# First attention of a two-layer transformer: output products of two units in one PSUM bank, scaled latent probabilities, merged first score tiles, negated maxima

## The chip, the cores and the metric

The kernel runs on the 8 cores of one Trainium2 chip, one program for all, without communication between them. The time is that of the slowest core for one execution on the device, in microseconds (us). Engines are named as in the profile: PE is TensorE (PEld its weight loads), DVE is VectorE, ACT is ScalarE, POOL is GpSimd, SP issues the transfers.

## The reference, cut to what matters

Two transformer layers follow each other. The change is in the attention of the first, which attends twice with the same queries, once to keys and values of 8 groups of 4 heads and once to latent keys and values of each of the 32 heads:

```python
q = (x @ w_q).reshape(bsz, q_len, H, HD).transpose(0, 2, 1, 3)      # H = 32, HD = 128
k = (x @ w_k) ...; v = (x @ w_v) ...                                # 8 groups
lq = x @ w_lq
lk = (lq @ w_lk) ...; lv = (x @ w_lv) ...                           # 32 heads
q, k, lk = rope(q), rope(k), rope(lk)
attn = causal_attn(q, repeat(k), repeat(v), SCALE)                  # softmax(q k^T * SCALE) v
lat = causal_attn(q, lk, lv, SCALE)
return attn @ w_o + lat @ w_lo
```

A batch has 512 tokens of width 512; the first layer's attention is computed for all 512 on every core.

## The kernel before, in words

The stage is `latent_attention`. Every product of 32-bit numbers is made of three matmuls on a high and a low part (`mm3`, lines 59 to 64, so most matmuls of the profile have the lines L62 to L64). The high part is a copy by ScalarE, the low part a subtraction: GpSimd makes it for the weights (L469) and for keys and queries (L490), VectorE for the rest.

The work is 64 units: unit u = 2h is head h's own attention, u = 2h + 1 its latent one. Tokens stand in four tiles of 128, tile i sees (i + 1) x 128 keys. The stage runs in steps; in step s every engine goes through a fixed list, so each engine's queue is an order written out by hand:

- TensorE: scores of unit s (four tiles), transposes of unit s - 1 (10 blocks, in three pieces through `ps_t`), output products of unit s - 3 (`out_product`, four token tiles, through the two banks of `ps_x`), probabilities times values of unit s - 2 (`output`), and then the projections that `items(s)` names: q of a head in even steps, lk of a head in odd steps, vT, v, lv and k of a group in steps 0, 1, 2 and 5 of each eight. `ps_x` is used in turn by output products and projections: an item waits until the one two places before it is out of its bank.
- VectorE: mask and row maximum of each score tile (`maxima`, L673), the negated and scaled maxima of a unit (L680), accumulation of the output products, times the inverse of the unit's sum (L715), low parts (L690, L697), inverse sums (L685), and the projections out of PSUM: for a rope item the product with the cosine (L623), which waits for ScalarE's swap.
- ScalarE: exponentials (L551), high parts, the split of weights that have landed (`split_pieces`, L524), and for rope items the swap of the two halves (L531, L532).
- GpSimd, for each step in this order:

```python
for item in turning:                      # rope items of the step
    rotated(item)                         # waits for ScalarE's swap; sine product L481, sum L484
meanwhile = 0 if len(turning) > 1 else 1
for piece in found[:meanwhile]:
    split_low(piece)                      # L469
for item in turning[:1]:
    rope_low(item)                        # L490, waits for ScalarE's high part
for piece in found[meanwhile:]:
    split_low(piece)
```

`piece_steps[s]` is the list `found`: the weights that are split in step s. wo(u), the output weights of unit u, stands at step u, q(h) at step 2h - 4. Four slots hold wo, six slots of a ring hold what lands.

Of the kernel before, what the change touches and what calls it, by code (L numbers as in the profile page):

```python
# [24 lines left out]
P = 128  # L25
# [6 lines left out]
HD = 128  # L32
# [19 lines left out]
SCORE_ORDER = (2, 0, 3, 1)  # L52
SCORE_AT = [0, 128, 384, 768]
# [166 lines left out]
def latent_attention(nc, a, ident, modT, gates, hT, acc, x, ps_wide, ring, norm, next_norm, prefetch):  # L220
# [10 lines left out]
    LAG = 3  # L231
    DIRECT = 4
    FIRST_STEP = -2
    STEPS = range(FIRST_STEP, U + LAG)
    WS, QS = 4, 4
# [3 lines left out]
    AHEAD = 2  # L239

# [10 lines left out]
    def items(s):  # L251
# [17 lines left out]
        if s == FIRST_STEP or (s + 3) % UB == 0 and 0 < (s + 3) // UB < GROUPS:  # L269
            found.append(("k", (s + 3) // UB, 0))  # L270
        return found


    order = [("lq", 0, 0)]
    for s in STEPS:
        order += [("wo", s - LAG, t) for t in range(TB) if 0 <= s - LAG < U] + items(s)
# [29 lines left out]
    with Scope(nc, "a0") as sc:  # L306
# [6 lines left out]
        kT, v, qT = sc.split("kT", [P, S]), sc.split("v", [P, TB, HD]), sc.split("qT", [P, 2, S])  # L313
        lkT, lv = sc.split("lkT", [P, S]), sc.split("lv", [P, TB, GH * HD])
# [7 lines left out]
        oT = sc.split("oT", [P, 2, S])  # L322
        mx, neg = (sc.sb(n, [P, 2, TB]) for n in ("mx", "neg"))
        total, inv = (sc.sb(n, [P, 4, TB]) for n in ("total", "inv"))
        silu_c = sc.sb("silu_c", [P, 2, D])
        gate, gate_sign = sc.sb("gate", [P, NC]), sc.sb("gate_sign", [P, NC])
        ps_s, ps_o = ps_wide[:, 0:3], ps_wide[:, 3]
        ps_t = sc.ps("ps_t", [P, 2, 512])
# [7 lines left out]
        (hi_step, split_done, swap_done, sin_done, rot_done, rope_lo, rope_hi, plain_hi, scored, masked, neg_done, exp_done,  # L336
# [3 lines left out]
                "masked", "neg_done", "exp_done", "inv_done", "pT_done", "pT_hi", "pT_lo", "o_done", "o_hi", "o_lo",  # L340
# [1566 lines left out]
```

## Time and profile before

| | |
|---|---|
| median of 3 runs | 1135.9 us (1126.67 to 1224.77) |
| profiled execution | 1124.36 us |
| its span, slowest core | 1122.1 us (cores 1114.8 to 1122.1) |
| mean granted TensorE clock of the cores | 0.973 to 0.978 |
| busy, share of the span | PE 93%, PEld 78%, DVE 73%, ACT 60%, POOL 59% |
| first attention | about 27 to 802 us of the span |

The profile is that of the slowest core, in one execution; about 2 us of the 1124.36 lie outside the span. A matmul's shown duration overlaps the next one's: the distance of two starts is its cost. The granted clock is given as a share of 2.4 GHz; its other level is 1.2 GHz, shown as 0.50.

### The profile page before, as it was taken

The numbers are of one execution on the slowest core, as the hardware profiler recorded it, in microseconds if no ns is written. First come the engines' busy times: TensorE is split into PE (matmuls) and PEld (weight loads), VectorE is DVE, ScalarE is ACT, GpSimd is POOL, SyncE is SP. The second block draws the span as 40 slices with busy tenths as digits, with TensorE's granted clock in tenths as the row PEclk, the third lists the DMA queues.
The fourth block names the chain that finished last, engine by engine and source line by source line (L and its number), as shares of the span: only waits on it lengthen the run. The fifth ranks groups of instructions, "written<-read, shape, count | busy, mean of one in ns | idle before, by whom it ended". The sixth has DMA issues, their size and how long they took to land. (4 is left out here: it accounts for less than half of the span.)

```text
span 1122.1 us, 17603 instructions; the slowest of 8 cores (1114.8 to 1122.1 us)
## 1 busy us (share of the span) xinstructions
PE 1041.7 (93%) x5437; PEld 874.1 (78%) x5437; DVE 816.5 (73%) x1828; ACT 670.8 (60%) x1550; POOL 657.0 (59%) x511
## 2 busy tenths in 40 slices
PE   3989999999989999999998999999888878999987
PEld 2778888888878888888887888888666666888765
DVE  5358877877887887888688677868859754555557
ACT  4557755765755675576475566746367226667454
POOL 3656845764664585467467556737366507686353
PEclk8999999999999999999999999999998899999989
DMA  9211422242141223213221212211142025665561
GB/s 248 64 29 57 96 65 76 56 115 66 39 122 39 76 66 105 66 50 111 76 57 57 57 39 57 67 40 37 38 133 76 19 75 143 158 160 151 149 191 56
DMA packets 76810, 94.86 MB, mean 85 GB/s; under 512 B 5712, under 2 KB 40528, under 8 KB 76720
## 3 DMA queue, kind: packets, MB, share of 16 engines
q1 hardware_dynamic: 76720, 93.75, 30.0%
q8 instruction: 45, 0.74, 0.3%
q14 instruction: 45, 0.37, 0.1%
HBM read 93.21 MB, written 0.26 MB: 83 GB/s over the span
## 5 line engine op out<-in xcount | busy, mean ns | idle before, releaser
L551 ACT ACTIVATE a_prob<-a_prob,a_neg 128x384 f32<-128x384 f32 (+3 forms) x256 | 141.4, 555 | 174.5 <-DVE a_neg L680 174.5
L481 POOL TENSOR_TENSOR a_rope<-a_rope,a_sin 128x512 f32<-128x512 f32 x72 | 92.8, 1289 | 213.0 <-ACT a_rope L532 213.0
L715 DVE SCALAR_TENSOR_TENSOR all_acc<-a_ps_x,a_inv,all_acc 128x512 f32<-128x512 f32 x236 | 176.4, 747 | 21.1 <-PE a_ps_x L64 3.0
L673 DVE CUSTOM_DVE_ANT_0 a_prob<-wide_ps_wide,a_mask 128x384 f32<-128x384 f32 (+3 forms) x256 | 112.6, 485 | 47.1 <-PE wide_ps_wide L64 47.0
L62 PE MATMUL a_ps_x<-a_wo_lo,a_oT_hi 128*128 128x512 f32 x256 | 112.2, 438 | 13.2 <-DVE a_rope L623 8.9
L697 DVE TENSOR_TENSOR a_pT_lo<-a_ps_t,a_pT_hi 128x384 fp32r<-128x384 f32 (+1 forms) x192 | 109.1, 596 | 11.2 <-ACT a_pT_hi L560 5.6
L484 POOL TENSOR_TENSOR a_rope<-a_rope 128x512 f32<-128x512 f32 x72 | 94.4, 1311 | 13.8 <-DVE a_rope L623 3.1
L64 PE MATMUL a_ps_x<-a_wo_hi,a_oT_hi 128*128 128x512 f32 x256 | 100.6, 393 | 0.0
L63 PE MATMUL a_ps_x<-a_wo_hi,a_oT_lo 128*128 128x512 f32 x256 | 100.4, 392 | 0.0
L469 POOL TENSOR_TENSOR a_wo_lo<-wide_ring,a_wo_hi 128x512 fp32r<-128x512 f32 x65 | 84.5, 1300 | 24.4 <-ACT a_wo_hi L524 24.4
L843 PE MATMUL a_ps_t<-all_ident,a_prob 128*128 128x128 f32 x640 | 91.1, 273 | 3.4 <-DVE a_pT_lo L697 3.4
L560 ACT ACTIVATE a_pT_hi<-a_ps_t 128x384 fp32r<-128x384 f32 (+1 forms) x192 | 91.7, 512 | 1.2 <-PE a_ps_t L843 1.1
L843 PEld LDWEIGHTS a_ps_t<-all_ident,a_prob 128*128 128x128 f32 x640 | 75.0, 141 | 12.2 <-issue 3.8
L531 ACT ACTIVATE a_rope<-a_ps_x 64x512 f32<-64x512 f32 x72 | 42.8, 595 | 53.1 <-PE a_ps_x L64 52.0
L62 PEld LDWEIGHTS a_ps_x<-a_wo_lo,a_oT_hi 128*128 128x128 f32 x256 | 48.5, 189 | 29.3 <-issue 22.5
L623 DVE TENSOR_TENSOR a_rope<-a_ps_x,a_cos 128x512 f32<-128x512 f32 x72 | 49.6, 688 | 29.2 <-ACT a_rope L532 29.2
L971 POOL TENSOR_TENSOR moe_w_lo<-wide_ring,moe_w_hi 128x512 fp32r<-128x512 f32 x24 | 34.6, 1464 | 46.3 <-ACT moe_w_hi L994 46.3
L490 POOL TENSOR_TENSOR a_lkT_lo<-a_rope,a_lkT_hi 128x512 fp32r<-128x512 f32 x32 | 41.2, 1289 | 31.2 <-ACT a_lkT_hi L540 31.2
L64 PEld LDWEIGHTS a_ps_x<-a_wo_hi,a_oT_hi 128*128 128x128 f32 x256 | 48.2, 188 | 11.4
L62 PE MATMUL wide_ps_wide<-a_kT_lo,a_qT_hi 128*128 128x384 f32 (+3 forms) x160 | 53.7, 335 | 3.4 <-DVE a_qT_lo L1437 3.4
L490 POOL TENSOR_TENSOR a_qT_lo<-a_rope,a_qT_hi 128x512 fp32r<-128x512 f32 x32 | 41.2, 1288 | 25.6 <-ACT a_qT_hi L540 25.6
L634 DVE TENSOR_TENSOR a_lv_lo<-a_ps_x,a_lv_hi 128x512 fp32r<-128x512 f32 x32 | 22.0, 692 | 46.6 <-ACT a_lv_hi L543 46.6
(355 smaller groups left out, 3304.2 us busy)
## 6 DMA issues: line engine op xcount, KB each, us to landing
wide_ring<-in_L_attn_w_q SPq DMA_DIRECT2D x64, 256.0 KB, 3.4
wide_ring<-in_L_attn_w_o SPq DMA_DIRECT2D x64, 256.0 KB, 2.7
all_x<-in_L_wmod SPq DMA_DIRECT2D x11, 1024.0 KB, 6.4
wide_ring<-in_L_attn_w_lv SPq DMA_DIRECT2D x32, 256.0 KB, 3.1
wide_ring<-in_L_attn_w_lo SPq DMA_DIRECT2D x32, 256.0 KB, 2.7
wide_ring<-in_L_ffn_w SPq DMA_DIRECT2D x24, 256.0 KB, 3.0
wide_ring<-in_L_attn_w_k SPq DMA_DIRECT2D x16, 256.0 KB, 2.9
wide_ring<-in_L_attn_w_v SPq DMA_DIRECT2D x16, 256.0 KB, 3.1
```

Of the source, the lines that this page charges most:

```text
L62: pe.matmul(out, ah, bl, start=start, stop=False, skip_group_check=True)
L63: pe.matmul(out, al, bh, start=False, stop=False, skip_group_check=True)
L64: return pe.matmul(out, ah, bh, start=False, stop=stop, skip_group_check=True)
L469: pool.tensor_tensor(lo, raw[:, n % RAW, :], hi.bitcast(F32), ALU.subtract).then_inc(split_done, 1)
L481: pool.tensor_tensor(swapped[:, n % 2], swapped[:, n % 2], k["sin"][:], ALU.mult).then_inc(sin_done, 1)
L484: pool.tensor_tensor(turned[:, n % 2], turned[:, n % 2], swapped[:, n % 2], ALU.add).then_inc(rot_done, 1)
L551: act.activation(row, row, ACT.Exp, bias=neg[:, u % 2, i:i + 1], scale=SCALE, accum_out=total[:, u % 4, i:i + 1]).then_inc(exp_done, 1)
L560: act.activation(pT.hi[:, part], ps_t[:, (3 * u + pc) % 2, 0:part.stop - part.start], ACT.Copy).then_inc(pT_hi, 1)
L673: dve.tensor_tensor_reduce(prob[:, u % 2, SCORE_AT[i]:SCORE_AT[i] + (i + 1) * P], ps_s[:, bank, at:at + (i + 1) * P], k["mask"][:, S - (i ...
L697: dve.tensor_tensor(pT.lo[:, part], ps_t[:, (3 * u + pc) % 2, 0:part.stop - part.start], pT.hi[:, part].bitcast(F32), ALU.subtract).then_i ...
L715: dve.scalar_tensor_tensor(total_to[:, t, :], bank_of(item), inv[:, u % 4, t:t + 1], total_to[:, t, :], ALU.mult, ALU.add).then_inc(bank_f ...
L843: last = pe.transpose(ps_t[:, n % 2, at:at + P], prob[:, u % 2, SCORE_AT[i] + j * P:SCORE_AT[i] + (j + 1) * P], ident[:])
```

## The change

The output products of a head's two units add up in one bank (`out_product(h, t)`, six matmuls) and are accumulated once, with the inverse of the own unit's sum. For that the latent probabilities are scaled by the ratio of the own to the latent sum: VectorE makes the ratio (`inverse`), ScalarE scales the four tiles (`scale_latent`), and the latent unit's transposes wait for that. The tile of 128 keys of both units is one score tile of 2 x 128 columns in the own unit's step, written to the bank of the 256-column tile; in the latent unit's step the 256-column tile waits until the merged tile's latent half is masked. The maxima come out negated and scaled, and the exponentials wait for each tile alone. Around this the lists move: q is projected in odd steps and lk in even ones, wo(u) is split at step u + 2, a head's output products are made in steps 2h + 4 and 2h + 5, two token tiles each, the spread of a gate goes from VectorE to ScalarE, and one filler of matmuls at step 0 is gone. GpSimd's list is as before.

```diff
+UNIT_BANK = [(2, 256), (2, 0), (1, 0), (0, 0)]
+UNIT_ORDER = (2, 1, 0, 3)
...
-    LAG = 3
+    LAG = 4
     DIRECT = 4
-    FIRST_STEP = -2
-    STEPS = range(FIRST_STEP, U + LAG)
-    WS, QS = 4, 4
+    FIRST_STEP = -3
+    STEPS = range(FIRST_STEP, U + 3)
+    WS, QS, OS = 4, 3, 3
...
-        g, step = (0, s - FIRST_STEP) if s < UB else divmod(s, UB)
-        if step == 0:
+        g, step = divmod(s, UB) if s >= UB else (0, None)
+        if step == 0 or s == FIRST_STEP:
             found.append(("vT", g, 0))
-        if step == 1:
+        if step == 1 or s == FIRST_STEP + 1:
             found.append(("v", g, 0))
         if step in (1, 2):
             found += [("lv", g, 2 * (step - 1) + t) for t in range(2)]
+        elif step is None:
+            found += [("lv", 0, t) for t in {-1: (0, 1), 0: (2,), 1: (3,)}.get(s, ())]
+        if (s + 3) % K == 0 and (s + 3) // K < HEADS:
+            found.append(("q", (s + 3) // K, 0))
         if (s + 2) % K == 0 and (s + 2) // K < HEADS:
-            found.append(("q", (s + 2) // K, 0))
-        if (s + 2) % K and (s + 1) // K < HEADS:
-            found.append(("lk", (s + 1) // K, 0))
-        if s == FIRST_STEP or (s + 3) % UB == 0 and 0 < (s + 3) // UB < GROUPS:
+            found.append(("lk", (s + 2) // K, 0))
+        if (s + 3) % UB == 0 and (s + 3) // UB < GROUPS:
             found.append(("k", (s + 3) // UB, 0))
         return found
 
+    def products(s):
+
+        h, second = divmod(s - LAG, K)
+        if not 0 <= h < HEADS:
+            return []
+        if h == HEADS - 1:
+            return [] if second else [(h, t) for t in range(TB)]
+        return [(h, 2 * second + t) for t in range(2)]
...
-        piece_steps[s - 2].append(("lk", g, 0))
+        piece_steps[s - 3].append(("lk", g, 0))
     for h in range(1, HEADS):
-        piece_steps[max(K * h - 4, FIRST_STEP)].append(("q", h, 0))
+        piece_steps[max(K * h - 5, FIRST_STEP)].append(("q", h, 0))
     for u in range(U):
-        piece_steps[u].append(("wo", u, 0))
+        piece_steps[min(u + 2, U)].append(("wo", u, 0))
...
+        def scored_by(u):
+
+            return (K * TB - 1) * (u // K) + TB * (u % K)
...
-                act.wait_ge(neg_done, u + 1)
                 for i in tiles:
+                    act.wait_ge(masked, TB * u + (0, 2, 1, 3).index(i) + 1 if u % K else TB * u + UNIT_ORDER.index(i) + 1)
                     row = prob[:, u % 2, SCORE_AT[i]:SCORE_AT[i] + (i + 1) * P]
-                    act.activation(row, row, ACT.Exp, bias=neg[:, u % 2, i:i + 1], scale=SCALE,
+                    act.activation(row, row, ACT.Exp, bias=neg[:, u % 2, i:i + 1], scale=-1.0,
                                    accum_out=total[:, u % 4, i:i + 1]).then_inc(exp_done, 1)
...
+                if u >= OS:
+                    act.wait_ge(proj_done, use["wo", (u - OS) // K, TB - 1])
+                act.activation(oT.hi[:, u % OS, :], ps_o, ACT.Copy).then_inc(o_hi, 1)
...
+            def scale_latent(u):
+
+                if not exists(u) or u % K == 0:
+                    return
+                act.wait_ge(ratio_done, u // K + 1)
+                for i in range(TB):
+                    row = prob[:, u % 2, SCORE_AT[i]:SCORE_AT[i] + (i + 1) * P]
+                    act.activation(row, row, ACT.Copy, scale=ratio[:, u // K % 2, i:i + 1]).then_inc(scaled, 1)
+
+            def spread_gate(item):
+
+                n = 1 + GATE_ITEMS.index(item[1])
+                act.wait_ge(gate_step, 4 * n)
+                for m in range(NC):
+                    act.activation(gate_rows[:, m], k["mask"][:, 0:P], ACT.Identity, bias=gate[:, m:m + 1]).then_inc(gate_ready, 1)
...
                 split_pieces(s)
+                scale_latent(s)
                 for item in items(s):
                     if is_rope(item) and not alone:
                         swap(item)
...
+                    second = u % K
+                    i = ((0, 2, 1, 3) if second else UNIT_ORDER)[n]
+                    bank, at = UNIT_BANK[i]
+                    at += P if second and i == 0 else 0
+                    dve.wait_ge(scored, scored_by(u) + (n if second else (1, 3, 3, 4)[n]))
                     dve.sem_inc(dve_waits, 1)
                     dve.tensor_tensor_reduce(prob[:, u % 2, SCORE_AT[i]:SCORE_AT[i] + (i + 1) * P],
                                              ps_s[:, bank, at:at + (i + 1) * P], k["mask"][:, S - (i + 1) * P:S],
-                                             1.0, LOWEST, ALU.add, ALU.max, mx[:, u % 2, i:i + 1]).then_inc(masked, 1)
-
-            def negative(u):
-                if exists(u):
-                    dve.wait_ge(masked, TB * (u + 1))
-                    dve.tensor_scalar(neg[:, u % 2], mx[:, u % 2], -SCALE, None, ALU.mult).then_inc(neg_done, 1)
+                                             -SCALE, -LOWEST, ALU.add, ALU.min, neg[:, u % 2, i:i + 1]).then_inc(masked, 1)
...
                     dve.wait_ge(exp_done, TB * (u + 1))
-                    dve.reciprocal(inv[:, u % 4], total[:, u % 4]).then_inc(inv_done, 1)
+                    h = u // K
+                    if u % K == 0:
+                        dve.reciprocal(inv[:, h % 4], total[:, u % 4]).then_inc(inv_done, 1)
+                    else:
+                        dve.reciprocal(inv_latent[:, h % 2], total[:, u % 4]).then_inc(latent_inv, 1)
+                        dve.wait_ge(latent_inv, h + 1)
+                        wait(dve, scaled, TB * (h - 1))
+                        dve.tensor_tensor_reduce(ratio[:, h % 2], total[:, (u - 1) % 4], inv_latent[:, h % 2], 1.0, 0.0,
+                                                 ALU.mult, ALU.add, ratio_sum[:]).then_inc(ratio_done, 1)
...
+                found = products(s)
+                for h, t in found[:1]:
+                    accumulate(h, t)
                 if s >= U:
                     o_low(s - 2)
                 pT_low(s - 1, 0)
-                accumulate(s - LAG, 2)
-                accumulate(s - LAG, 3)
+                for h, t in found[1:]:
+                    accumulate(h, t)
                 if s < U:
                     o_low(s - 2)
                 pT_low(s - 1, 1)
+                inverse(s)
...
-                for i in SCORE_ORDER:
-                    bank, at = SCORE_BANK[i]
-                    mm3(pe, ps_s[:, bank, at:at + (i + 1) * P], (qh[:, i * P:(i + 1) * P], ql[:, i * P:(i + 1) * P]),
-                        (kh[:, 0:(i + 1) * P], kl[:, 0:(i + 1) * P]), True, True).then_inc(scored, 1)
+                for i in UNIT_ORDER:
+                    bank, at = UNIT_BANK[i]
+                    rows = (qh[:, i * P:(i + 1) * P], ql[:, i * P:(i + 1) * P])
+                    if i == 0 and not latent:
+                        both = ps_s[:, bank, at:at + K * P].rearrange("p (k n) -> p k n", k=K)
+                        mm3(pe, both, rows, (kh[:, :, 0:P], kl[:, :, 0:P]), True, True).then_inc(scored, 1)
+                    elif i:
+                        if i == 1 and latent:
+                            pe.wait_ge(masked, TB * u + 1)
+                        mm3(pe, ps_s[:, bank, at:at + (i + 1) * P], rows,
+                            (kh[:, latent, 0:(i + 1) * P], kl[:, latent, 0:(i + 1) * P]), True, True).then_inc(scored, 1)
...
-                pe.wait_ge(exp_done, TB * (u + 1))
+                if u % K:
+                    pe.wait_ge(scaled, TB * (u // K + 1))
+                else:
+                    pe.wait_ge(exp_done, TB * (u + 1))
...
+            def out_product(h, t):
+
+                item = ("wo", h, t)
                 wait(pe, bank_free, use[item] - 2)
-                mm3(pe, bank_of(item), oT[:, u % 2, t * P:(t + 1) * P], wo[:, u % WS, :], True, True).then_inc(proj_done, 1)
+                for u in range(K * h, K * h + K):
+                    pe.wait_ge(o_lo, u + 1)
+                    pe.wait_ge(split_done, piece_n["wo", u, 0] + 1)
+                    last = mm3(pe, bank_of(item), oT[:, u % OS, t * P:(t + 1) * P], wo[:, u % WS, :], u % K == 0, u % K == K - 1)
+                last.then_inc(proj_done, 1)
...
+                found = products(s)
+                early = 2 if s % K or s == STEPS[-1] else 1
                 scores(s)
                 if s < U:
                     transposes(s - 1, 0)
-                out_product(s - LAG, 0)
-                out_product(s - LAG, 1)
+                for h, t in found[:early]:
+                    out_product(h, t)
                 output(s - 2)
                 if s >= U:
                     transposes(s - 1, 0)
-                out_product(s - LAG, 2)
-                out_product(s - LAG, 3)
+                for h, t in found[early:]:
+                    out_product(h, t)
```

## Rows read from the trace of the kernel before

**Rows 1.** Busy time from 60 to 800 us in stretches: their sum and mean.

```profile
sum 740.00, PE 725.56 PEld 621.20 DVE 586.45 ACT 467.26 POOL 458.40; mean PE 90.70 PEld 77.65 DVE 73.31 ACT 58.41 POOL 57.30
```

**Rows 2.** Who waited for whom, 60 to 800 us: total, times, longest.

```profile
POOL a_rope L481 <- ACT a_rope L532: 206.2, 50, 9.7
```

**Rows 3.** Timeline of TensorE, one latent step: start, duration, what.

```profile
408.74 0.33 PE L62 MATMUL wide_ps_wide<-a_lkT_lo,a_qT_hi 128*128 128x384 f32 x1
...
409.26 0.23 PE L62 MATMUL wide_ps_wide<-a_lkT_lo,a_qT_hi 128*128 128x128 f32 x1
...
409.55 0.45 PE L62 MATMUL wide_ps_wide<-a_lkT_lo,a_qT_hi 128*128 128x512 f32 x1
...
410.31 0.28 PE L62 MATMUL wide_ps_wide<-a_lkT_lo,a_qT_hi 128*128 128x256 f32 x1
...
410.67 0.60 PE L843 MATMUL a_ps_t<-all_ident,a_prob 128*128 128x128 f32 x4
411.02 0.48 PE L62 MATMUL a_ps_x<-a_wo_lo,a_oT_hi 128*128 128x512 f32 x1
...
412.50 0.39 PE L62 MATMUL wide_ps_wide<-a_pT_lo,a_lv_hi 128*128 128x512 f32 x1
...
414.36 0.44 PE L62 MATMUL a_ps_x<-a_wo_lo,a_oT_hi 128*128 128x512 f32 x1
```

**Rows 4.** Timeline of TensorE: start of a query projection, and what follows it.

```profile
428.50 0.39 PE L62 MATMUL a_ps_x<-wide_hT_lo,a_wq_hi 128*128 128x512 f32 x1
...
431.22 0.33 PE L62 MATMUL wide_ps_wide<-a_lkT_lo,a_qT_hi 128*128 128x384 f32 x1
```

**Rows 5.** VectorE by form, 60 to 800 us: count, busy, mean ns, idle.

```profile
L715 DVE SCALAR_TENSOR_TENSOR all_acc<-a_ps_x,a_inv,all_acc 128x512 f32<-128x512 f32 x236 | 176.4, 747 | 21.1 <-PE a_ps_x L64 3.0 <-DVE all_acc L715 1.0
...
L623 DVE TENSOR_TENSOR a_rope<-a_ps_x,a_cos 128x512 f32<-128x512 f32 x69 | 47.5, 688 | 23.4 <-ACT a_rope L532 23.4
...
L673 DVE CUSTOM_DVE_ANT_0 a_prob<-wide_ps_wide,a_mask 128x128 f32<-128x128 f32 x63 | 18.0, 285 | 0.0
```

**Rows 6.** Timeline of ScalarE: two weight splits, first half of a swap.

```profile
419.82 1.14 ACT L524 ACTIVATE a_wlv_hi<-wide_ring 128x512 fp32r<-128x512 f32 x2
...
431.42 0.59 ACT L531 ACTIVATE a_rope<-a_ps_x 64x512 f32<-64x512 f32 x1 [2.71 <-PE a_ps_x L64]
```

**Rows 7.** Timeline of GpSimd after that swap.

```profile
432.70 1.29 POOL L481 TENSOR_TENSOR a_rope<-a_rope,a_sin 128x512 f32<-128x512 f32 x1 [4.11 <-ACT a_rope L532]
434.14 1.29 POOL L484 TENSOR_TENSOR a_rope<-a_rope 128x512 f32<-128x512 f32 x1
435.40 1.29 POOL L469 TENSOR_TENSOR a_wq_lo<-wide_ring,a_wq_hi 128x512 fp32r<-128x512 f32 x1
437.68 1.29 POOL L490 TENSOR_TENSOR a_qT_lo<-a_rope,a_qT_hi 128x512 fp32r<-128x512 f32 x1 [0.99 <-ACT a_qT_hi L540]
438.93 1.29 POOL L469 TENSOR_TENSOR a_wo_lo<-wide_ring,a_wo_hi 128x512 fp32r<-128x512 f32 x1
```

**Rows 8.** ScalarE by form, 60 to 800 us.

```profile
L551 ACT ACTIVATE a_prob<-a_prob,a_neg 128x512 f32<-128x512 f32 x63 | 45.1, 715 | 0.0
...
L551 ACT ACTIVATE a_prob<-a_prob,a_neg 128x128 f32<-128x128 f32 x63 | 24.4, 387 | 0.0
```

**Rows 9.** Timeline of TensorE: two first matmuls after idle times (in brackets).

```profile
604.44 0.47 PE L62 MATMUL a_ps_x<-a_wo_lo,a_oT_hi 128*128 128x512 f32 x1 [2.99 <-DVE a_rope L623]
...
849.34 0.58 PE L1202 MATMUL wide_ps_wide<-moe_abs_sums,moe_ones 128*128 128x16 f32 x2 [4.13 <-DVE moe_abs_sums L1062]
```

**Rows 10.** Stretches after these: busy times, granted clock (PEclk), DMA.

```profile
605.00:609.00 4.00, 4.00 (x16) 3.62 (x15) 2.76 (x6) 2.36 (x7) 3.01 (x3) 0.57 0.21 58
849.00:855.00 6.00, 5.66 (x18) 4.68 (x19) 5.96 (x9) 5.04 (x9) 3.60 (x3) 0.54 0.30 87
```

**Rows 11.** Source lines of VectorE: duration in ns, least/median/most.

```profile
L680 DVE TENSOR_SCALAR a_neg<-a_mx x64: 170/709/1320, 51.9 to 788.7; 128x4 f32<-128x4 f32 x64
...
L654 DVE CUSTOM_DVE_ANT_0 a_misc<-all_x,a_silu_c x40: 659/691/1277, 141.5 to 597.5; 128x512 f32<-128x512 f32 x40
```

More of the change, by code:

```diff
@@ L321, in latent_attention @@
         pT = sc.split("pT", [P, PT_AT[4] + S])
-        oT = sc.split("oT", [P, 2, S])
-        mx, neg = (sc.sb(n, [P, 2, TB]) for n in ("mx", "neg"))
-        total, inv = (sc.sb(n, [P, 4, TB]) for n in ("total", "inv"))
+        oT = sc.split("oT", [P, OS, S])
+        neg, total, inv, inv_latent, ratio = (sc.sb(n, [P, slots, TB]) for n, slots in (
+            ("neg", 2), ("total", 4), ("inv", 4), ("inv_latent", 2), ("ratio", 2)))
+        ratio_sum = sc.sb("ratio_sum", [P, 1])
         silu_c = sc.sb("silu_c", [P, 2, D])
@@ L335, in latent_attention @@
             sc.sem(n) for n in ("c_in", "const_in", "silu_done", "mod_step", "gate_step", "gate_ready"))
-        (hi_step, split_done, swap_done, sin_done, rot_done, rope_lo, rope_hi, plain_hi, scored, masked, neg_done, exp_done,
+        latent_inv, ratio_done, scaled = (sc.sem(n) for n in ("latent_inv", "ratio_done", "scaled"))
+        (hi_step, split_done, swap_done, sin_done, rot_done, rope_lo, rope_hi, plain_hi, scored, masked, exp_done,
          inv_done, pT_done, pT_hi, pT_lo, o_done, o_hi, o_lo, proj_done, bank_free, x_back, dve_waits) = (
@@ L390, in weight_free @@
                 if g >= WS:
-                    wait(eng, proj_done, use["wo", g - WS, TB - 1])
+                    wait(eng, proj_done, use["wo", (g - WS) // K, TB - 1])
                 elif g == WS - 1:
@@ L585, in _ @@
                 turning = [item for item in items(s - 1) if is_rope(item)]
-                exponentials(s, SCORE_ORDER[:2])
+                exponentials(s, UNIT_ORDER[:2])
                 if s >= U:
@@ L593, in _ @@
                     o_high(s - 2)
-                exponentials(s, SCORE_ORDER[2:])
+                exponentials(s, UNIT_ORDER[2:])
                 pT_high(s - 1, 1)
@@ L599, in _ @@
                     swap(items(s)[0])
+                for item in items(s):
+                    if item[0] == "gate":
+                        spread_gate(item)
                 split_pieces(s)
+                scale_latent(s)
                 for item in items(s):
@@ L786, in project @@
                 if kind == "gate":
-                    pe.wait_ge(gate_ready, NC * (1 + [("gate", m, 0) for m in range(n + 1) if MODS[m][1] in GATE_KIND].index(item)))
+                    pe.wait_ge(gate_ready, NC * (1 + GATE_ITEMS.index(n)))
                     for m in range(NC):
@@ L823, in scores @@
                 h, latent = divmod(u, K)
-                keys = ("lk", h, 0) if latent else ("k", h // GH, 0)
-                ready(("q", h, 0))
-                ready(keys)
-                (qh, ql), (kh, kl) = target(("q", h, 0)), target(keys)
-                wait(pe, masked, TB * u)
-                for i in SCORE_ORDER:
-                    bank, at = SCORE_BANK[i]
-                    mm3(pe, ps_s[:, bank, at:at + (i + 1) * P], (qh[:, i * P:(i + 1) * P], ql[:, i * P:(i + 1) * P]),
-                        (kh[:, 0:(i + 1) * P], kl[:, 0:(i + 1) * P]), True, True).then_inc(scored, 1)
+                if not latent:
+                    ready(("q", h, 0))
+                    ready(("k", h // GH, 0))
+                    ready(("lk", h, 0))
+                qh, ql = target(("q", h, 0))
+                kh, kl = keysT.hi, keysT.lo
+                wait(pe, masked, TB * u)
+                for i in UNIT_ORDER:
[9 more added lines that the diff above has]
+                            (kh[:, latent, 0:(i + 1) * P], kl[:, latent, 0:(i + 1) * P]), True, True).then_inc(scored, 1)
             def transposes(u, pc):
@@ L887, in _ @@
                 for item in items(s):
-                    if s == 0 and item[0] == "q":
-                        keep_busy(pe, ps_o, ident, 14)
                     project(item)
```

95 lines of the change are left out of this document (40 added, 55 removed).

## The prediction

> **What bounds the kernel now.** I read the busy time of the first attention stage first. From 60 to 800 us TensorE is busy 725.6 of 740 us, VectorE 586.5, ScalarE 467.3, GpSimd 458.4 [rows 1]. TensorE sets the pace and stands idle for 14.4 us in all. The chain of waits of the whole span ends in the last stage and says nothing about this one, so I took the list of waits next: GpSimd stands 206 us before its sine product, 50 times, each time until ScalarE has swapped the halves of a projected key or query [rows 2]. GpSimd has time to spare, but its queue is held, at one fixed place, by ScalarE. Then I laid the timelines of one step side by side, since every queue is in order and the change moves work between steps.
>
> **TensorE in a step.** One latent step before: scores of 384, 128, 512 and 256 columns start 0.52, 0.29, 0.76 and 0.36 us apart, four transposes take 0.35, two output products (six matmuls) 1.48, the probabilities times values 1.86 [rows 3]; a query projection of twelve matmuls takes 2.72 [rows 4].
>
> **Parts that save.** The first tiles of both units become one 256-column tile: 2 x 0.29 - 0.36 = 0.22 us per head, 32 heads, 7 us on TensorE (between 0, if a two-block operand streams slower, and 9, two tiles for nothing). The output products keep their number of matmuls; only their banks halve. VectorE loses 128 accumulations of 0.747 us [rows 5] and 64 negations, and gains 32 small products. As VectorE waits for TensorE already, that is worth at most the idle 14.4 us; I take 10. OS, QS and the smaller lists cost nothing by themselves.
>
> **Part that costs: where the output weights are split.** wo(u) was split at step u and used at step u+3. It is now loaded and split at step u+2, and for the latent unit u = 2h+1 the first use is step 2h+4 = u+3 still. Three steps of lead become one. In an odd step s the lists are: items q, pieces q then wo. GpSimd's order for such a step is: wait for swap(q), sine product, sum, split q weights, low part of q, split wo. ScalarE's order is: output copy, two exponentials, two transposed copies, weight splits, the new scaling of four tiles, and only then swap(q). TensorE's order in step s+1 is: scores, four transposes, then the first output product, whose second half waits for wo(s-2), and everything of the step is queued behind it: the values product, the other output product, the remaining transposes, lk. VectorE sits in the accumulation behind that product.
>
> Length of GpSimd's chain, from the end of q's projection: swap 1.28 (431.42 to 432.70) [rows 6, 7], sine 1.44, sum 1.26, split 1.29, low part 1.25, split 1.29 [rows 7]: 7.8 us. In the trace it took 8.8, with 1 us of waiting for ScalarE; there nobody needed it for two more steps. TensorE reaches the wait after scores 0.52 + 0.36 + 0.36 + 0.76 = 2.0, transposes 0.35 and three matmuls 0.72: 3.1 us. So it must stand **7.8 - 3.1 = 4.7 us per head**, even if ScalarE swaps at once. This part doesn't hang on the durations' fine size, as all of it is one queue.
>
> ScalarE does not swap at once. After the odd step's values product ends at 0.52 + 0.36 + 0.76 + 0.35 + 2.96 + 1.86 = 6.8 us from the step's start, it needs 0.5 for the output copy, 0.39 + 0.72 for two exponentials [rows 8], 0.9 for two copies, 0.55 for each weight split [rows 6] and the four scalings. No row shows a scaling of such a tile; the nearest are the exponentials of the same tiles, from 0.39 to 0.72 [rows 8], 2.2 us for four, and copies of 512 columns 0.53 apart; I take 1.6 (1.0 to 2.2). TensorE is through with q at 6.8 + 0.55 + 2.72 = 10.1. By the place of the step in a group of eight:
> - s = 3 mod 8 (splits q, wo, k): swap starts at 6.9 + 2.5 + 1.65 + 1.6 = 12.6, 2.5 late: 7.2 us. Seven of these, and a lighter one of 4.5 at s = 59, which has no q weights to split: 55 us.
> - s = 5 (splits lk, q, wo, v, lv; two items, q and k): TensorE has 2.7 us more, ScalarE is 0.9 late, and GpSimd has k's sine and sum and lk's split ahead: 11.8 - 3.1 + 0.9 = 9.6, seven times: 67.
> - s = 7 (q, wo, two lv): 3.0 late: 7.7, seven times: 54.
> - s = 1 (v, two lv and q on TensorE): ScalarE is in time, 4.7; but the copy of v comes after the scaling, at 6.9 + 2.5 + 1.1 + 1.6 = 12.1, and with that copy (0.6) and the low part (0.7, as the cosine product [rows 5]) its bank is free at 13.4, where TensorE wants it for the second lv at 6.8 + 0.55 + 0.4 + 2.72 = 10.5: 2.9 more. 7.6, seven times: 53.
>
> Together 229 us (29 x 4.7 = 136 with ScalarE always in time; 29 us more with the trace's 1 us).
>
> **Second cost: the shared bank of the merged tile.** In a latent step the second score tile now waits until VectorE has masked the merged tile's latent half. lk is the last item of every even step, so VectorE first turns lk: it waits for the swap (1.28), multiplies by the cosine (0.69) and then masks (0.29) [rows 5 to 7]: 2.3 us after the step starts, where TensorE is there at 0.52. 1.75 us, 32 times: 56 us (0 to 60).
>
> **The clock.** TensorE's granted clock fell after idle times in this trace: after 2.99 us without work the next 4 us show 0.57 of 2.4 GHz, after 4.13 us the next 6 us show 0.54 [rows 9, 10]. That is 0.43 x 4 = 1.7 and 0.46 x 6 = 2.8 us lost. I take 2.2 for each of 29 stalls: 64 us (0 to 81). If the 1.75 us idle does it too, up to 31 x 1.7 = 53 more; it is shorter than the idle times of these rows, so I take none.
>
> **Where a page speaks against a part.** The negation of four columns took from 170 to 1320 ns, and a reduction with both inputs in on-chip memory from 659 to 1277 [rows 11], while GpSimd's own instructions take about 1290 [rows 7]. The Trainium skill, page "SBUF — State Buffer", section "Who interferes with whom", says that a VectorE instruction with two SBUF inputs contends with a GpSimd instruction that reads SBUF, and the later one is held to its end. By that rule the new ratio (two inputs there) could be held by one such instruction a head, and the sum would be up to 29 x 1.3 = 38 us more. At that point GpSimd stands in its wait for the swap [rows 2], so the trace gives none.
>
> **Fill and tail.** The first scores now need lk too, and the last head's 24 matmuls come together: +4 us (0 to 10).
>
> **Sum.** 1124.4 (the profiled execution) - 7 - 10 + 229 + 56 + 64 + 4 = 1460; I say 1455. The profiled execution lies 1% below the median of 1135.9 and near the lowest; 2%, about 22 us, is about what a measurement here can tell from no change.
>
> **Rivals.** (a) Faster or equal: the low part of wo is there within 3.1 us of the projection's end and the bank wait is hidden. Then TensorE stays the bound and 1124.4 - 17 = 1107 results. It needs GpSimd to split ahead of the rope, and the decisive point is those 3.1 us against 7.8. For it speaks only that both engines have spare time [rows 1]. (b) The queue stalls as said, but ScalarE is in time and the clock holds: 1124.4 - 17 + 136 + 56 + 4 = 1303; 1367 with the clock lost. For it: ScalarE is idle over a third of the time. (c) Both stalls lower the clock, and GpSimd's chain takes 8.8: 1460 + 53 + 29 = 1542. (d) The ratio is held at the port: 1455 + 38 = 1493. (e) The change doesn't do what it says: the merged tile saves nothing, 7 us, inside the others.
>
> **How the numbers follow.** Forecast (1410 to 1480) 0.50, (b) 0.26, (c) 0.12, (d) 0.05, (a) 0.07, of which 0.03 are over 2% faster and 0.02 within 2%, and 0.02 some smaller slowdown. Range 1320 to 1545: it leaves out (a) and part of (b). Faster 0.03, same 0.02, slower 0.95.
>
> **What would show it.** Right: TensorE's idle time before the output products of even steps, 29 times, released by GpSimd's split of wo, 4 to 10 us long; GpSimd's order swap, sine, sum, split, low, split unbroken ahead of each; idle time of about 1.8 us inside the latent scores, released by VectorE's mask; granted clock well below 1 through the stage; VectorE busy less. Wrong: if the split of wo ends before TensorE's transposes of that step, the first cost is gone; if clock and idle time are as said but ScalarE swaps at the projection's end, the sizes of the four kinds were too large.

## The result and the profile after

The changed kernel takes 1522.5 us (median of 4 runs, 1520.6 to 1523.3), beside 1131.3 us of the kernel before on the same chip: 1.350 times as long, 95% interval 1.344 to 1.356. The profiled execution has a span of 1520.6 us on its slowest core (1513.2 to 1520.6) against 1122.1, and a granted clock of 0.871 to 0.873 against 0.973 to 0.978. Of the run with separate score tiles, told below, only two executions were undisturbed, so it stands without an interval, and in the two runs built on it that move the first copy some cores ran at a lower clock than the others even in the best executions, so there the spans of the others are compared.

The page of the slowest core gives busy time, share of the span and instructions:

```profile
PE 1149.0 (76%) x5327; PEld 947.0 (62%) x5327; DVE 695.5 (46%) x1684; ACT 750.9 (49%) x1694; POOL 648.5 (43%) x511
```

The same stretch of time as [rows 1], busy time of each engine, then clock, DMA share and GB/s:

```profile
60.00:800.00 740.00, 541.07 (x2484) 450.27 (x2484) 307.19 (x807) 359.06 (x845) 296.48 (x236) 0.85 0.17 47
```

TensorE was busy for 725.6 of these 740 us [rows 1]; now for 541. The span grew by 398.5 us: TensorE's busy time by 107.3 (1149.0 - 1041.7), its idle time by 291.2. The busy time grew though matmuls were taken away: that is the clock, 0.85 in this stretch against 1.00 before. The list of waits of the whole span names the idle time (who <- for whom: total, times, longest):

```profile
POOL a_rope L502 <- ACT a_rope L553: 595.2, 56, 17.4
...
PE a_ps_x L64 <- POOL a_wo_lo L490: 184.9, 30, 8.9
...
PE wide_ps_wide L64 <- DVE a_neg L715: 70.9, 32, 3.7
...
PE a_ps_x L64 <- DVE a_v_lo L675: 19.1, 8, 2.7
...
PE a_ps_x L833 <- ACT a_misc L606: 12.4, 4, 3.1
...
PE a_ps_t L899 <- ACT a_prob L599: 10.2, 11, 2.4
```

In this order: GpSimd at its sine product, as in [rows 2] but longer; TensorE at the output weights, at the merged tile's bank, at v's bank, at the spread gate, at the scaled probabilities. TensorE's five sum to 297.5 us, 6 more than the growth of its idle time. Here is one odd step's end on ScalarE, against [rows 6]: four scalings (shown as one line of four), then the swap.

```profile
617.44 1.91 ACT L599 ACTIVATE a_prob<-a_prob,a_ratio 128x128 f32<-128x128 f32 x4
619.38 0.59 ACT L552 ACTIVATE a_rope<-a_ps_x 64x512 f32<-64x512 f32 x1
```

GpSimd behind it, against [rows 7]: sine product, sum, q weights, low part of q, output weights, without a gap.

```profile
620.66 1.27 POOL L502 TENSOR_TENSOR a_rope<-a_rope,a_sin 128x512 f32<-128x512 f32 x1 [9.23 <-ACT a_rope L553]
622.07 1.26 POOL L505 TENSOR_TENSOR a_rope<-a_rope 128x512 f32<-128x512 f32 x1
623.29 1.26 POOL L490 TENSOR_TENSOR a_wq_lo<-wide_ring,a_wq_hi 128x512 fp32r<-128x512 f32 x1
624.51 1.26 POOL L511 TENSOR_TENSOR a_qT_lo<-a_rope,a_qT_hi 128x512 fp32r<-128x512 f32 x1
625.73 1.26 POOL L490 TENSOR_TENSOR a_wo_lo<-wide_ring,a_wo_hi 128x512 fp32r<-128x512 f32 x1
```

And TensorE, first matmuls after idle times (in brackets, with what ended them):

```profile
362.12 0.76 PE L64 MATMUL a_ps_x<-a_wo_lo,a_oT_hi 128*128 128x512 f32 x1 [4.75 <-POOL a_wo_lo L490]
...
377.94 0.38 PE L64 MATMUL wide_ps_wide<-a_keysT_lo,a_qT_hi 128*128 128x256 f32 x1 [1.71 <-DVE a_neg L715]
...
412.78 0.58 PE L64 MATMUL wide_ps_wide<-a_keysT_lo,a_qT_hi 128*128 128x256 f32 x1 [3.69 <-DVE a_neg L715]
...
619.40 0.66 PE L899 MATMUL a_ps_t<-all_ident,a_prob 128*128 128x128 f32 x4 [1.06 <-ACT a_prob L599]
627.14 0.77 PE L64 MATMUL a_ps_x<-a_wo_lo,a_oT_hi 128*128 128x512 f32 x1 [6.38 <-POOL a_wo_lo L490]
```

The split at 625.73 ends at 626.99, and the product starts at 627.14. The 4 us behind the first three of these starts (the last three numbers are clock, DMA share, GB/s), against [rows 10]:

```profile
362.12:366.12 4.00, 4.00 (x11) 3.42 (x12) 1.35 (x2) 0.00 (x0) 0.00 (x0) 0.50 0.00 0
377.94:381.94 4.00, 4.00 (x21) 3.38 (x22) 2.29 (x8) 2.34 (x6) 3.86 (x4) 1.00 0.79 294
...
412.78:416.78 4.00, 4.00 (x13) 3.41 (x14) 1.56 (x6) 2.13 (x6) 2.33 (x2) 0.50 0.12 18
```

After 4.75 us the clock stands at its lower level, after 1.71 at the full one, after 3.69 at the lower.

### The profile page after: what moved, and what is told of

Read it like the earlier page. It is cut to its first block and busy times, and to the rows that moved or that the text cites. A ratio compares the mean times of both kernels' runs of the same rounds, so it can differ in the third digit from the quotient of the medians.

```text
span 1520.6 us, 17281 instructions; the slowest of 8 cores (1513.2 to 1520.6 us)
## 1 busy us (share of the span) xinstructions
PE 1149.0 (76%) x5327; PEld 947.0 (62%) x5327; DVE 695.5 (46%) x1684; ACT 750.9 (49%) x1694; POOL 648.5 (43%) x511
## 5 line engine op out<-in xcount | busy, mean ns | idle before, releaser
L64 PE MATMUL a_ps_x<-a_wo_lo,a_oT_hi 128*128 128x512 f32 x256 | 128.9, 503 | 191.2 <-POOL a_wo_lo L490 184.9
L759 DVE SCALAR_TENSOR_TENSOR all_acc<-a_ps_x,a_inv,all_acc 128x512 f32<-128x512 f32 x116 | 87.1, 751 | 339.5 <-issue 240.8
L590 ACT ACTIVATE a_oT_hi<-wide_ps_wide 128x512 fp32r<-128x512 f32 x64 | 38.2, 597 | 369.2 <-PE wide_ps_wide L66 369.2
L64 PE MATMUL wide_ps_wide<-a_keysT_lo,a_qT_hi 128*128 128x256 f32 (+2 forms) x224 | 79.9, 357 | 70.9 <-DVE a_neg L715 70.9
L65 PE MATMUL a_ps_x<-a_wo_hi,a_oT_lo 128*128 128x512 f32 x256 | 113.3, 443 | 0.0
L899 PE MATMUL a_ps_t<-all_ident,a_prob 128*128 128x128 f32 x640 | 98.2, 287 | 10.2 <-ACT a_prob L599 10.2
L64 PEld LDWEIGHTS wide_ps_wide<-a_keysT_lo,a_qT_hi 128*128 128x128 f32 x224 | 43.6, 195 | 83.7 <-DVE a_neg L715 81.2
L511 POOL TENSOR_TENSOR a_keysT_lo<-a_rope,a_keysT_hi 128x512 fp32r<-128x512 f32 x40 | 51.5, 1288 | 70.4 <-ACT a_keysT_hi L561 70.3
L66 PE MATMUL wide_ps_wide<-a_keysT_hi,a_qT_hi 128*128 128x256 f32 (+2 forms) x224 | 77.1, 344 | 0.0
L65 PE MATMUL wide_ps_wide<-a_keysT_hi,a_qT_lo 128*128 128x256 f32 (+2 forms) x224 | 76.7, 342 | 0.0
L64 PE MATMUL a_ps_x<-a_wlv_lo,wide_hT_hi 128*128 128x512 f32 x128 | 57.7, 450 | 19.5 <-DVE a_v_lo L675 19.1
```

The lines of the kernel that those rows point to most:

```text
L64: pe.matmul(out, ah, bl, start=start, stop=False, skip_group_check=True)
L65: pe.matmul(out, al, bh, start=False, stop=False, skip_group_check=True)
L66: return pe.matmul(out, ah, bh, start=False, stop=stop, skip_group_check=True)
L759: dve.scalar_tensor_tensor(total_to[:, t, :], bank_of(item), inv[:, h % 4, t:t + 1], total_to[:, t, :], ALU.mult, ALU.add).then_inc(bank_f ...
L899: last = pe.transpose(ps_t[:, n % 2, at:at + P], prob[:, u % 2, SCORE_AT[i] + j * P:SCORE_AT[i] + (j + 1) * P], ident[:])
```

## The experiments

The theory was the prediction's: GpSimd's late split of the output weights, then the merged tile's bank, then the clock behind both. The rivals were the scaling on ScalarE and the wait of VectorE's own list. All ratios are to the kernel before on the same chip, with 95% intervals. That kernel's median there lay between 1125 and 1134 us, so a difference of a few us between runs on different chips says nothing. The edits are cut to the lines that matter.

**The output weights one step earlier, in the latent units.** Based on the changed kernel, nothing else touched.

```diff
-        piece_steps[min(u + 2, U)].append(("wo", u, 0))
+        piece_steps[min(u + 2 - u % K, U)].append(("wo", u, 0))
```

> The changed kernel with one edit: the output weights of a latent unit are split at step u+1 (an even step, together with the own unit's) and no longer at u+2. Nothing is left out. If the split that stands behind q's rope on GpSimd is the main cost, the 184.9 us that TensorE waits for it go, and with them the clock lost after 30 idle times (2.2 us each, 64): 1522 - 185 - 64 = about 1275, range 1240 to 1320. Rival, the scaling of the latent probabilities on ScalarE is what TensorE really waits for, and the split only ends last: TensorE then waits for the scaling instead, and the time stays above 1430.

1275.9 us, 1.133 (1.131 to 1.135): 247 us of the loss are back. The wait for the output weights is gone; TensorE's largest are now

```profile
PE wide_ps_wide L64 <- DVE a_neg L715: 74.6, 32, 4.8
PE a_ps_x L64 <- DVE a_v_lo L675: 16.5, 8, 2.3
PE a_ps_x L64 <- issue: 13.0, 7, 2.0
PE a_ps_x L833 <- ACT a_misc L606: 12.4, 4, 3.1
```

**The same split, only ahead in GpSimd's list.** The step stays u + 2; in odd steps wo stands first in the list and GpSimd splits it before it waits for the swap.

```diff
+    for s, found in piece_steps.items():
+        if s % K:
+            found.sort(key=lambda piece: piece[0] != "wo")
...
+                early = [piece for piece in found if piece[0] == "wo"] if s % K else []
+                for piece in early:
+                    split_low(piece)
+                found = [piece for piece in found if piece not in early]
                 for item in turning:
                     rotated(item)
```

> The changed kernel with another cure of the same place: the output weights stay at step u+2, but in odd steps they are first in the list, and GpSimd splits them ahead of q's rope instead of behind it. Nothing is left out. If only the place in GpSimd's queue counts, this gives the same as the earlier split: 1240 to 1320, and within 25 us of it. Rival, the weights come late for another reason (their transfer, a free slot, ScalarE's high part): the wait stays and the time is above 1430.

1289.4 us, 1.145 (1.143 to 1.147): 233 us are back with the weights still loaded and split in the same step. Their load and high part stand earlier in that step too, but the lines above have GpSimd at work without a gap from the swap to the split, so it wasn't waiting for the high part. So it isn't the step that costs, it is the place behind the swap in GpSimd's queue.

**The late split alone, in the kernel before.**

```diff
-        piece_steps[u].append(("wo", u, 0))
+        piece_steps[min(u + 2, U)].append(("wo", u, 0))
```

> The kernel before with one part of the change alone: the output weights of every unit are split at step u+2 instead of step u, still used at step u+3. Nothing is left out. Theory: GpSimd's chain behind a swap then ends after TensorE needs it in every step: even steps (q) 7.8 - 2.2 = 5.6 us, odd steps (lk, one link less twice) 5.3 - 2.2 = 3.1 us, 31 times each: 270 us, and 1.7 us of clock for 62 idle times, 105: about 1495 (1400 to 1550). Rival: the cost comes from the combination with the new scaling and not from the late split: below 1200.

1561.2 us, 1.387 (1.384 to 1.390): slower than the whole change. The list of waits shows why: TensorE waits ahead of output products 62 times for 323.3 us, where I had expected 270, since in this kernel each unit has products of its own, not each head. The list names no releaser ("issue"), but in the timeline each of the 62 waits ends 0.1 us after GpSimd's split of output weights. The cause holds, and my size for it was too small.

**The mask ahead of lk.** VectorE masks the merged tile's latent half before it takes lk out of its bank.

```diff
-                maxima(s, () if short else (0, 1))
+                first = (0,) if short and s % K else () if short else (0, 1)
+                maxima(s, first)
```

> The changed kernel with one edit: in a latent step VectorE masks the merged tile's latent half first and takes lk out of its bank after that. Nothing is left out. If the wait of the second score tile is a cost of its own, its 70.9 us go, and none to 50 us of lost clock with them: 1400 to 1450. Rival, it only covers a part of the longer wait behind it (ScalarE's chain starts at the same time anyway): above 1490.

1484.5 us, 1.318 (1.316 to 1.320): 38 us back, not the 70 and more that I had expected. The wait falls from 70.9 to 43.5 us and doesn't go, because lk was not all that stood ahead of the mask. VectorE's timeline of the changed kernel ahead of the 3.69 us wait above shows the rest: two products of the modulation, one of them 1.52 us long, and lk's cosine product, before the mask at 412.44.

```profile
409.55 0.68 DVE L695 CUSTOM_DVE_ANT_0 a_misc<-all_x,a_silu_c 128x512 f32<-128x512 f32 x1
...
410.39 1.52 DVE L695 CUSTOM_DVE_ANT_0 a_misc<-all_x,a_silu_c 128x512 f32<-128x512 f32 x1
...
411.84 0.68 DVE L664 TENSOR_TENSOR a_rope<-a_ps_x,a_cos 128x512 f32<-128x512 f32 x1
412.44 0.28 DVE L715 CUSTOM_DVE_ANT_0 a_prob<-wide_ps_wide,a_mask 128x128 f32<-128x128 f32 x1
```

**Both cures together.** The first edit and the one above.

> The changed kernel with the earlier split and the mask first. Nothing is left out. Both waits gone, TensorE is the bound again but for small waits that remain: the second lv projection of a group (19 us before), the gate rows (12), the scaling (10 to 30): 1107 + 19 + 12 + 20 + some lost clock = 1130 to 1180. If the clock has another cause than the idle times, it stays below 0.95 in this stage and the time above 1200.

1228.9 us, 1.091 (1.090 to 1.093), above the expected range: the mask wait still stands at 41.6 us (25 times), v at 16.5, lk ("issue") at 13.1, the gate at 12.4. The time lies where the other guess put it, that the clock has a cause of its own. But the granted clock is 0.95 from 58 to 918 us, and all its 17 falls there begin during an idle time of TensorE of 1.93 us or more, or within 2 us after one, so the idle times that are left suffice for it.

**A filler in the wait.** In even steps TensorE does 44 transposes of the identity into the bank of the next latent output ahead of the first output product. In 12 of the 30 waits they last until the weights are there; in the other 18 TensorE still waits, 1.62 to 4.85 us each:

```profile
PE a_ps_x L64 <- POOL a_wo_lo L490: 52.8, 18, 4.8
```

```diff
+                if found and s % K == 0 and s < U:
+                    wait(pe, o_lo, s - 2)
+                    keep_busy(pe, ps_o, ident, 44)
```

> The changed kernel with 44 transposes of the identity, about 5 us of work that nothing reads, put on TensorE just before the first output product of every even step, where it waits for the output weights (4.75 to 8.95 us, 30 times). No result changes. Theory: the idle time there costs 185 us by itself and about 1.7 us more each time through the lowered clock, so filling most of it gives back the clock alone: 30 x 1.7 = 51 us, 1470 (1455 to 1490), with TensorE's granted clock up from 0.87 to about 0.92. Rival: the clock falls for the 1.7 us waits of the scores anyway, so nothing comes back: 1515 to 1530. Rival: the filler delays the products: slower than 1530.

1471.4 us, 1.307 (1.305 to 1.310). More work and 51 us less time, at a granted clock of 0.937 to 0.946: so much of the loss is the lower clock behind these waits alone. It is nearly all of it there: behind the 18 waits that are left, the clock still takes 14 us.

**The swap ahead of the scaling.** In odd steps without lv, ScalarE swaps q before it scales.

```diff
+                ahead = [item for item in items(s) if item[0] == "q"] if s % K and not any(x[0] == "lv" for x in items(s)) else []
+                for item in ahead:
+                    swap(item)
                 scale_latent(s)
```

> The changed kernel with ScalarE's swap of q put ahead of the scaling of the latent probabilities, in the odd steps without lv (22 of 29 stalls). Nothing is left out. Theory: GpSimd's chain starts with the swap, so where ScalarE was late by the scaling (1.9 us) the weights come 1.5 to 1.9 us earlier; the wait for the scaling grows by about 1, but that lies inside the same stall. 14 or 15 stalls of the kind with one rope item gain 1.5 to 1.9 each: 1522 - 25 = 1497 (1485 to 1508). Rival: ScalarE's place does not matter, the wait is GpSimd's work alone: 1515 to 1530.

1487.0 and 1492.0 us, 1.323 (1.320 to 1.327). The wait for the output weights falls by 50 us (184.9 to 135.2), and the wait for the scaled rows rises by 22 (10.2 to 32.0).

**Early weights and separate tiles.** The first edit, and the score tiles as in the kernel before; the shared output bank, the scaling and the negated maxima stay.

```diff
-                for i in UNIT_ORDER:
-                    bank, at = UNIT_BANK[i]
+                for i in SCORE_ORDER:
+                    bank, at = SCORE_BANK[i]
```

> The earlier split, and the first score tiles of the two units apart again, each in its own step and bank as before, so that no score tile waits for a mask. Nothing is left out. Theory: from the run with the earlier split alone (1275.9) the 74.6 us of waiting for the mask go and 32 x 1.7 = 54 us of clock, 7 us of matmuls come back: 1154 (1135 to 1180), below the 1229 of the mask put first. Rival: the merged tile pays, and what the mask wait covers (ScalarE, VectorE's modulation) is late anyway: 1200 to 1240.

1194.5 and 1194.9 us, 1.062 of before. The merged tile so costs some 81 us net (1275.9 - 1194.5), where it saves 7 us of matmuls, as forecast. 40 us more remain than I had expected. TensorE's waits show where:

```profile
PE a_ps_x L64 <- DVE a_v_lo L675: 17.2, 8, 2.5
PE a_ps_x L64 <- issue: 13.1, 7, 2.0
PE a_ps_x L831 <- ACT a_misc L606: 12.8, 4, 3.2
...
PE a_ps_t L891 <- ACT a_prob L599: 7.5, 6, 3.1
```

The seven of "issue" stand ahead of lk's product. In the timelines GpSimd's split of lk's weights, behind two rope items whose swaps came after the scaling, runs from 221.86 to 223.14 in one of them, and the product starts at 223.24; the other six end 0.1 us behind such a split too. So I read them as that; the bank, which the next expectation names, isn't it.

**The first copy ahead of the scaling.** The kernel above; in every odd step ScalarE takes out the step's first projected row (q or v) before it scales.

> The output weights split one step earlier and the score tiles left apart, as in the run before, whose profiled execution had a span of 1192.2 us; beside that ScalarE, in the odd steps, takes the first projected row of the step (q or the transposed v) out of PSUM ahead of the 1.9 us of scaling and not behind it. Theory: what that run had over the kernel before is the place of the scaling on ScalarE. TensorE's waits there for v 17.2, for the latent keys' bank (named issue) 13.1, for scaled rows 7.5, for a rotated row 4.4 and for lv 3.1 are 45 us; most of them go, the lowered clock behind them gives back some 10, and the time falls to about 1145 (1130 to 1170). TensorE can still wait for scaled rows, since the scaling now starts later. Rival: the waits come from VectorE's order or from the banks themselves; then they stay and the time is 1185 to 1200.

Between 1202.0 and 1204.7 us, 1.069 (1.066 to 1.072). On cores 0 to 3 of the profiled execution the span is 1182.5 to 1194.3 us, beside 1183.1 to 1192.2 in the run above: no gain that can be told. v's wait is down to 3.2 us and lk's is gone from the list, as I had thought, but the scaled rows now come later (29.9 us on core 0):

```profile
PE a_ps_t L896 <- ACT a_prob L599: 26.5, 16, 2.7
...
PE a_ps_x L64 <- DVE a_v_lo L680: 3.2, 7, 0.5
```

**The gate's step.** The same, with one output product instead of two ahead of the latent output in the four steps with a gate.

```diff
-                early = 2 if s % K or s == STEPS[-1] else 1
+                early = 2 if s % K and [item for item in items(s)[:1] if item[0] != "gate"] or s == STEPS[-1] else 1
```

> The kernel of the run with the first copy ahead of the scaling, and in the four steps with a gate row only one of the two output products stands ahead of the latent output, so that the other lies between the latent output and the spreading of the gate. Theory: TensorE's four waits for the spread gate (12.8 us) come from the two products both ahead; with 1.4 us of product between, they fall by 1.4 each and by the clock behind them: 1130 to 1145, 6 to 10 below the other. Rival: the first transposes' rows or the latent probabilities come late in these steps and the wait only moves: no difference.

1.063 (1.059 to 1.067), an interval that overlaps the one above, with spans of 1182.1 and 1186.6 us on cores 0 and 1; the gate wait is 12.1 us against 12.8. The place of the product isn't the cause; what else ScalarE has ahead of the spread wasn't varied, so the cause stays open.

**The scaling on VectorE.** Early weights, separate tiles, and the four scalings behind VectorE's ratio.

```diff
+                    dve.tensor_scalar(row, row, ratio[:, u // K % 2, i:i + 1], None, ALU.mult).then_inc(scaled, 1)
```

> The output weights split one step earlier, the score tiles left apart, and the scaling of the latent probabilities on VectorE, behind the ratio and the transposed rows, instead of on ScalarE. With the scaling on ScalarE this kernel's span was 1192.2 us; putting one copy ahead of the scaling there only moved the wait (v and the latent keys' bank fell from 30 us to 3, scaled rows rose from 7.5 to 26.5). Theory: the scaling is 1.9 us per head too much for ScalarE in the odd steps, wherever it stands, and VectorE, which has 42% of the span idle, can bear it: the 45 us of waits go for the most part, 10 us of lowered clock with them: about 1140 (1120 to 1165). Rival: on VectorE it stands ahead of the next rotated row and of the mask, and the wait moves once more: 1180 to 1210.

1169.9 us, 1.042 (1.035 to 1.049). 25 us less than on ScalarE, 5 above the expected range: the wait for v falls to 3.7 us, but TensorE still waits for scaled rows,

```profile
PE a_ps_t L891 <- DVE a_prob L727: 19.7, 11, 2.4
```

**The negated maxima alone, in the kernel before.**

```diff
-                act.wait_ge(neg_done, u + 1)
                 for i in tiles:
+                    act.wait_ge(masked, TB * u + SCORE_ORDER.index(i) + 1)
...
-                                             1.0, LOWEST, ALU.add, ALU.max, mx[:, u % 2, i:i + 1]).then_inc(masked, 1)
+                                             -SCALE, -LOWEST, ALU.add, ALU.min, neg[:, u % 2, i:i + 1]).then_inc(masked, 1)
```

> The kernel before with the negated maxima alone: the mask writes the negative of the scaled maximum with a minimum, the exponentials wait for their own tile, and the 64 small negations (170 to 1320 ns each) go from VectorE. Theory: TensorE was busy for 757.2 of 775 us in the stage, so an engine off the path gains nothing that can be seen: 1118 to 1133, within 1% of before. Rival: the earlier exponentials also take away part of the 10.5 us for which TensorE waited for a rotated row: up to 1.5% faster.

1106.8 us (median of 5 runs), 0.984 (0.981 to 0.987): faster than both kernels, by less than 2%. It is at the rival's size; my theory's 1118 to 1133 missed. The whole gain lies in the first attention: the kernel before, from its first masked score to its last accumulation, and then this run:

```profile
50.20:814.70 764.50, 747.34 (x4044) 637.12 (x4042) 603.69 (x1397) 477.56 (x1163) 462.25 (x361) 1.00 0.23 65
51.00:796.70 745.70, 739.28 (x4044) 634.74 (x4042) 554.43 (x1333) 493.23 (x1163) 458.23 (x361) 1.00 0.23 66
```

TensorE idles 10.8 us less there (6.4 for 17.2) and is busy 8.1 us less. Two waits of the whole span show where the idle time went, TensorE's for a rotated row and ScalarE's before the exponentials:

```profile
PE a_ps_x L62 <- DVE a_rope L623: 3.4, 8, 1.6
...
ACT a_prob L551 <- DVE a_neg L673: 32.4, 48, 1.4
```

In the kernel before the first was 10.5 us and the second, for the negations, 174.5. With the wait of 2.99 us of [rows 9] the low clock behind it [rows 10] is gone too, a part of the 8.1 us; what the rest of them is stays open.

## Why the prediction was right, and where its sizes were not

The sign and the three mechanisms came as forecast; the time, 1522.5, lies 67 us above the 1455 forecast, above that case's own 1410 to 1480, and nearer to rival (c). The misses by term add up to it: 1460 + 50 (clock) + 15 (bank) + 12 (gate) - 15 (output weights) = 1522. That an overestimate took off a part of the underestimates is luck.

- **The term that was mis-sized is the clock: 64 us forecast, 114 measured** (the 107.3 us by which TensorE's busy time grew, and the 7 of matmuls that the merged tile takes away). Behind the 30 waits for output weights the estimate was good: over the 6 us after each, the granted clock makes 67 us, 2.2 each (the sum of 6 x (1 - clock) over 30 such stretches), and the filler gave back 51. What failed is "I take none" for the merged tile's bank, together with its flat 1.75 us. By the same count in the stage 27 us lie behind the bank waits, 14 behind v's and 9 behind the gates'. The prediction gave a clock term to the waits for output weights alone.
- **The bank wait: 56 us forecast, 70.9 measured.** The chain swap, cosine, mask was right: 15 of the 32 waits last 1.52 to 1.71 us, and the clock stayed at the full level behind all 15. The other 17 last 1.84 to 3.70, since VectorE still has other work ahead, in 13 of them products of the modulation, in two the gate's small operations; behind 13 of the 17 the clock fell. I had counted lk alone as what stands ahead of the mask.
- **The output weights: 229 us forecast with v's bank, 214 measured** (184.9, 19.1 for v, 10.2 for scaled rows). The base chain of 4.7 us is 4.75 in the steps where ScalarE is in time, and in the four steps where TensorE itself has just stood 3.1 us for a gate. The steps with a late ScalarE were too long in the forecast: 6.38 against 7.2 and 7.7, and up to 8.95 against 9.6, though the scaling takes 1.91 us where I took 1.6. In the step shown TensorE waits 1.06 us for the scaled rows first, and that much of the lateness has then passed.
- **The gate: nothing forecast, 12.4 us measured.** I moved its spread to ScalarE in thought without putting a price on it.
- **VectorE freed: 10 us forecast, 4 for fill and tail against it;** the five waits exceed the growth of the idle time by 6, which is what is left for both together. TensorE's wait for a rotated row alone fell from 10.5 to 4.4 us.
- **The rivals.** (a) fell at its decisive point: GpSimd splits the output weights behind the rope, and even with the split ahead of it, in the second experiment, the time is 1.145 of before. (b) is out: ScalarE's swap begins behind the scaling, and the clock fell. (c), 1542, is nearest to the time, but half by luck: the clock did fall behind the bank waits too, yet behind 13 of 32 and for 27 us instead of 53, and the longer chain didn't come, 4.75 us where ScalarE is in time. (d) didn't come: the ratio took 161 to 166 ns in all 32 heads, and no instruction of GpSimd ran beside any of them. (e) is out: the merged tile takes 0.36 us from its first matmul to the next tile's in the lines below, and 0.35 or 0.36 in all 32 heads, against 2 x 0.29 for the two tiles before [rows 3].

```profile
471.44 0.28 PE L64 MATMUL wide_ps_wide<-a_keysT_lo,a_qT_hi 128*128 128x256 f32 x1
...
471.80 0.40 PE L64 MATMUL wide_ps_wide<-a_keysT_lo,a_qT_hi 128*128 128x512 f32 x1
```

What remains of the change without its two stalls is no gain either: with the scaling, new work of 1.9 us a head between the sum and the transposes, on either engine and wherever it was put here, the kernel stayed 4 to 7% slower than before. That this comes from the scaling and the gate, and not from the shared bank itself, is argued from the lists of waits and not shown; a shared bank with the scaling left out wasn't run.

## What to carry to other kernels

Before work is moved to a later step, write down for each in-order queue what stands ahead of it there and what that waits for; the free time of an engine says nothing of it, as GpSimd idled over half of the span while TensorE waited for it 30 times. A wait that is added must be priced with everything ahead of the releasing instruction, not only with the item that belongs to it. And a part that takes work off an engine that isn't the bound can still be the one that is worth keeping, if it shortens a chain: try the parts alone.

## What the runs showed of the hardware

- In the changed kernel idle times of TensorE of 1.52 to 1.71 us ahead of the merged tile's second user left the granted clock at its full level, 15 of 15; of those of 1.84 and 2.02 us four of eight were followed by a lower clock, and of those from 2.65 to 3.70 all nine. Behind waits for output weights of 4.75 us and more the granted clock of the next 4 us was 0.50 to 0.59 in 27 of 28 (0.65 behind one of 6.38). The length alone doesn't decide: in the kernel before the clock stayed full behind one wait of 3.12 us, while it fell behind the 2.99 us of [rows 9]. The line of that wait and the 4 us behind it:

```profile
316.58 0.47 PE L62 MATMUL a_ps_x<-a_wo_lo,a_oT_hi 128*128 128x512 f32 x1 [3.12 <-DVE a_rope L623]
316.58:320.58 4.00, 4.00 (x21) 3.52 (x22) 3.67 (x9) 2.71 (x8) 3.01 (x3) 1.00 0.06 13
```

- The modulation product took 678 to 1520 ns, median 682. The long one above began at 410.39, 0.5 us after GpSimd had begun its sine product, which lasted 1.49 us:

```profile
409.87 1.49 POOL L502 TENSOR_TENSOR a_rope<-a_rope,a_sin 128x512 f32<-128x512 f32 x1 [7.35 <-ACT a_rope L553]
```

  It ended 0.55 us after that one. Of the 40 products, the ten that began while such a sine product ran took 1.25 to 1.52 us, the other 30 at most 0.69. The Trainium skill, page "SBUF — State Buffer", section "Who interferes with whom", says that a VectorE instruction with two SBUF inputs contends with a GpSimd instruction that reads SBUF; the trace agrees here, with 1.52 us for 0.68. The rule that I had weighed for the ratio bit at another instruction, ahead of the mask.
